# A fused attention and gated-MLP block: TensorE without its six leading and four bridging passes of zeros

### Which function is being tuned?

```python
xn = layernorm(x)                                   # no scale, no shift
# attention: 32 query heads of 16, one shared key and value head, causal
q, k, v = xn @ wq, xn @ wk, xn @ wv
s = softmax(causal(q @ k.T / sqrt(16))) @ v @ wo
# gated MLP, hidden 1376, every linear with a low-rank part of rank 16
lin = lambda x, w, a, b: x @ w.T + (x @ a.T) @ b.T * 2.0
g = silu(lin(silu(lin(xn, w1, A1, B1)) * lin(xn, w3, A3, B3), w2, A2, B2))
out = x + s * g
```

### What was edited?

The two counts are set to 0. TensorE then issues neither the zero matmuls ahead of the first transposition nor those between the transpositions of tiles 0 and 1 and the first matmuls on x. A float32 matmul shows in the trace as two passes, so three of 512 columns are six rows and two of 256 columns are four. The tile of zeros is still set to 0, and its semaphore is still waited for.

```diff
-WARM_UP = 3
-
-BRIDGE = 2
+WARM_UP = 0
+
+BRIDGE = 0
 PER_SLOT = 13
```

### Where does the old version spend its time?

One profiled execution on the slowest core, in us unless ns is written; L12 is line 12 of the kernel. 1 busy time (PEld: TensorE's weight loads), 2 busy tenths in 40 slices (PEclk: granted clock), 3 DMA queues, 4 the chain that ended last, 5 costly groups with the idle time before them and its releaser, 6 DMA issues.

```text
span 312.6 us, 7060 instructions
## 1 busy us (share of the span) xinstructions
PE 306.6 (98%) x2585; PEld 240.6 (77%) x2585; DVE 221.1 (71%) x784; ACT 127.5 (41%) x208; POOL 137.5 (44%) x134
## 2 busy tenths in 40 slices
PE   7999999999999999999999999999999999999996
PEld 2977778878777686878779778868778768687885
DVE  7885887955796978398796839898675672553544
ACT  4756425125335351633515162636617355732000
POOL 1637662404316182663414133748878213793000
PEclk9999999999999999999999999999999999999999
DMA  7978591202601522082161007313622000220122
GB/s 228 349 223 128 132 176 60 73 0 57 109 4 65 104 72 67 29 168 70 35 124 48 21 19 122 96 57 81 129 68 71 2 4 3 67 69 0 69 101 102
DMA packets 15690, 26.57 MB, mean 85 GB/s; under 512 B 2308, under 2 KB 3428, under 8 KB 15656
## 3 DMA queue, kind: packets, MB, share of 16 engines
q1 hardware_dynamic: 15656, 26.12, 33.7%
HBM read 16.86 MB, written 2.10 MB: 61 GB/s over the span
## 4 chain that ended last, share of the span: by engine, by line
PE 88%; DVE 5%; SPq 3%; DMA 3%; ACT 1%; issue 1%; DVEq 0%
PE bank L783 34%; PE bank L893 20%; PE bank_pair L861 5%; PE bank_pair L654 4%; PE bank_pair L655 4%; PE bank_pair L656 4%; PE bank_pair L848 3%; PE bank_pair L812 2%; PE bank_pair L845 2%; PE bank_pair L865 2%; PE bank_pair L819 2%; PE bank_pair L687 2%; DMA stack<-qsplit 2%; DVE bank_pair L1224 1%; SPq L571 1%; SPq L587 1%
## 5 line engine op out<-in xcount | busy, mean ns | idle before, releaser
L783 PE MATMUL bank<-xsplit,w 64*128 64x512 f32 x1056 | 139.7, 392 | 0.2 <-DVE g L1208 0.2
L783 PEld LDWEIGHTS bank<-xsplit,w 64*128 64x128 f32 x1056 | 101.5, 185 | 14.0 <-issue 1.1
L1224 DVE CUSTOM_DVE_ANT_0 bank_pair<-bank_pair,mask 128x256 f32<-128x256 f32 (+1 forms) x256 | 82.7, 390 | 20.9 <-PE bank_pair L812 19.9
L1377 POOL TENSOR_SCALAR_AFFINE_SELECT p<-p 128x512 f32<-128x512 f32 (+1 forms) x48 | 38.0, 796 | 73.4 <-ACT p L1052 73.2
L1052 ACT ACTIVATE p<-bank_pair 128x1024 f32<-128x1024 f32 x48 | 48.4, 1026 | 52.1 <-PE bank_pair L845 50.8
L1313 POOL TENSOR_TENSOR w<-raw,w 128x512 fp32r<-128x512 f32 x22 | 28.3, 1292 | 41.2 <-DVE msplit L1236 26.8
L893 PE MATMUL bank<-w,xsplit 64*128 64x512 f32 x336 | 41.9, 390 | 0.3 <-PE bank L893 0.3
L893 PEld LDWEIGHTS bank<-w,xsplit 64*128 64x128 f32 x336 | 32.4, 185 | 6.6 <-issue 1.5
L1224 DVE DVE_READ_ACCUMULATOR2_ANT rowmax<- 128x1 f32 x256 | 35.6, 139 | 0.0
L1034 ACT ACTIVATE g<-bank 128x512 f32<-128x512 f32 x22 | 13.1, 597 | 45.9 <-PE bank L783 36.2
L893 PE MATMUL bank<-w,wq_s 64*128 64x512 f32 x192 | 24.7, 391 | 0.0
(11 more groups left out here) (130 smaller groups left out, 426.9 us busy)
## 6 DMA issues: line engine op xcount, KB each, us to landing
stack<-qsplit SPq DMA_DIRECT2D x48, 128.0 KB, 4.2
raw<-in_w13T SPq DMA_DIRECT2D x22, 256.0 KB, 4.5
raw<-in_w2T SPq DMA_DIRECT2D x11, 256.0 KB, 2.6
g<-in_x SPq DMA_DIRECT2D x8, 256.0 KB, 4.9
raw<-in_xT SPq DMA_DIRECT2D x8, 256.0 KB, 2.8
outT<-p SPq DMA_DIRECT2D x7, 256.0 KB, 2.0
raw<-in_wq SPq DMA_DIRECT2D x4, 256.0 KB, 5.3
stack<-mrow SPq DMA_DIRECT2D x64, 4.0 KB
```

The costliest lines, as they stand in the source:

```text
L783: mm = pe.matmul(bank[2 * half + w][:, :], w13[rows, t % 2, w, w_part, c * P:(c + 1) * P], x_parts(c, half)[m_part][rows], start=not strai ...
L1224: last = nc.vector.tensor_tensor_reduce(out=scores, in0=scores, in1=m, scale=1.0, scalar=-3.0e38, op0=ALU.add, op1=ALU.max, accum_out=out)
L1377: nc.gpsimd.affine_select(out=v, in_=v, compare_op=ALU.is_ge, fill=0.0, base=0, pattern=[[0, nh], [1, P]], channel_multiplier=-1).then_inc ...
```

### What were the times without the change?

| | |
|---|---|
| median of 3 runs | 314.37 us (314.25 to 314.58) |
| profiled execution, own time | 314.39 us |
| its span in the trace | 312.6 us |
| TensorE matmuls (PE) busy | 306.6 us, 98% of the span |
| VectorE / ScalarE / GpSimd busy | 221.1 / 127.5 / 137.5 us |
| share of PE in the chain that ended last | 88% |
| granted TensorE clock, all 40 slices | 9 tenths or more |

### What happened to the run time?

The edit cost 0.66% of the run time.

| | before | after |
|---|---|---|
| median | 314.38 us (4 runs, 314.25 to 314.58) | 316.34 us (4 runs, 315.83 to 317.37) |
| profiled execution, own time | 314.39 us | 316.04 us |
| its span | 312.6 us | 314.3 us |
| PE busy | 306.6 us | 302.8 us |

The ratio is 1.0066, interval 1.0053 to 1.008: slower by 0.66%, about 2.1 us. Both are slower; the size lies between 0.25% and 0.8%.

The account below looks back on a forecast made before the run. TensorE was taken to set the pace from the matmuls on x onward. A start 0.4 us later plus slow matmuls gave 1.8 or 2.8 us; the middle, taken as 2.2 us, gave 316.6 us, range 315.4 to 318.0.

Parts of the forecast that it names:

- Nothing is saved directly: First 9 us: zero passes end at 6.87 us, before the first tile (7.1); ScalarE's cast ends the bridge's gap; removal saves 0.
- The clock: Leading passes (0.89 us per 512 columns) ran near 1.2 GHz, later ones (bridge 0.26 us per 256) at 2.4.
- The start of the matmuls on x: Transpositions at 7.17 us run slower, the second cast ends some 0.4 us later, matmuls begin near 9.5 us.
- How long the level stays low: At least 5.3 us: from 7.17 us it ends at 12.5, or at 14.8 if the gap before 9.5 restarts it.
- the two sums, 1.8 and 2.8 us: Total delay: 1.35 + 0.4 = 1.8 us if low until 12.5 us; 5.3 x 0.45 + 0.4 = 2.8 us if until 14.8.
- A delay is hardly absorbed: TensorE sets the pace after the start and idles only 0.72 us in 240 (60 to 300 us), so the delay stays.
- The rival: Granted clock 1.00 is true, long passes slow for their own reasons, bridge held matmuls back: 314.1 us; chance within 0.2% 0.09.

### Why was the prediction right in its mechanism and where a step missed?

The main cause: with the six leading passes of zeros gone, TensorE meets the transpositions and the first matmuls on x at its lower clock level (1.2 GHz, by the durations). The first matmul on x starts 0.51 us later, the matmuls behind it take 1.59 us more, and 0.4 us of the sum is given back later. Removing those passes alone, with the bridge kept, made the kernel slower by a ratio of 1.0035 (1.0023 to 1.0048); removing the bridge alone gave 0.9995 (0.9985 to 1.0005); removing both gave 1.0066 (1.0053 to 1.008) in one measurement and 1.0039 (1.0025 to 1.0054) in another.

- **Nothing is saved directly.** The prediction said that the leading passes end before the first tile of x is ready, and that the bridge fills a gap whose end ScalarE sets. Right: with the bridge alone removed the first matmul on x started at 9.10 us for 9.13, and the time did not change. The 0.87 us that the chain of the kernel before put on the bridge were not a cost.
- **The clock.** It read from durations per column that the leading passes ran at 1.2 GHz and what followed at 2.4 GHz, against a granted clock shown as 1.00. Right: in the changed kernel eight equal matmuls of 256 columns took 1.91 us at 10.60 and 1.12 us at 14.45, both with a granted clock shown as 1.00, so the level is inferred from durations and no number of the clock shows it. That a mere first use of the instructions is not enough was shown by cutting the six passes to 64 columns each: 315.61 us against 314.48 before, no better than with none and the bridge kept (315.54 us). The Trainium skill (TensorE: Matmul & The Clock Gate, "Part 1: The HAM clock gate") says that the throttled level is the default and that activity releases it; these traces agree, with transpositions at 1.94 us for eight wherever TensorE had idled for 2 us or more before them, and 1.25 us right behind six long passes.
- **The start of the matmuls on x.** 0.4 us later was expected, from slower transpositions and so later casts. That is how it came, but somewhat larger: 0.51 us (9.64 for 9.13), although the first tile was ready 0.15 us earlier in that execution (7.02 for 7.17); counted from the first transposition it is 0.66 us.
- **How long the level stays low.** Taken from the leading passes' 5.3 us, an end at 12.5 or 14.8 us was expected. It was about 13.9 in one trace, between the two, and 15.1 in another of the same kernel, just past the later one: a length read from one trace is only a rough guide. Its price, taken as 0.45 us per us, was too high: 1.59 us over the 4.3 us from 9.64 to 13.9, which is 0.37, and 0.40 in the other trace (2.10 us over 5.3 us). The middle of the two sums, 1.8 and 2.8 us, is 2.3 us and not the 2.2 us taken, which matters little.
- **"A delay is hardly absorbed".** This is the step that missed. It looked at 60 to 300 us, where TensorE idles 0.72 us, and left out 32 to 60 us, where it idles as much, 0.69 us. There the kernel before waits 0.52 us at 32.54 us for a DMA of the queries; in the changed kernel that wait was gone, and the delay shrank from 2.10 us at the first hidden-layer matmul to 1.68 us, in the second trace of the same kernel from 2.76 to 2.14 us. Without this the profiled span would have grown by 2.1 us and not by 1.7. Such a wait need not give way, though. With the leading passes alone removed the queries' DMA came later by as much as TensorE did: the delay was 1.01 us before the wait and 1.00 us behind it, and a second wait for a DMA, of 0.51 us at 39.73 us, brought the span's growth to 1.4 us. Why the transfer kept up in one case and not in the other is not shown.

The range forecast, 315.4 to 318.0 us, thus holds both measurements, 316.34 and 315.84 us. Its middle, 316.6 us or 2.2 us more than before, was a little high, for the profiled pair by about the absorbed 0.4 us. That it lay so near the 2.10 us of the first hidden-layer matmul is in part luck: the start was taken too small and the price too high, and the other trace of the same kernel had 2.76 us there. The rival, that the shown clock is the truth and the time would be 314.1 us, is refuted by the durations above.

What stays open is whether the bridge is worth anything once the leading passes are gone: with the whole bridge the kernel took 315.54 us, and, measured at another time, with half of it 315.49 us against 315.84 us with none, with overlapping intervals. The trace with half a bridge was 1.5 us ahead at the first hidden-layer matmul (20.28 for 21.80) and 0.8 us ahead at the end (313.8 for 314.6).

### What carries over to other kernels?

Useless TensorE work while the engine would wait for its first data can be worth more than it costs: 5.35 us of passes of zeros, ended 0.3 us before the first real instruction, were worth 1.1 to 2.1 us, by the runs without them. Not every such stretch works: six passes of 64 columns, 1.54 us long and with 4.07 us of idling behind them, gave nothing; whether they were too short or ended too early was not separated. A short gap behind it needs no filler if the level is already up (0.71 us of idling cost nothing here). When a delay early on is priced, look for waits for DMA in every later stretch, the next one first: here one of 0.52 us gave way in the changed kernel, and one of 0.51 us moved along in the kernel that kept the bridge.

### What did the runs show of the hardware?

- The granted clock read 1.00 (0.999 in one run's mean) in stretches where equal TensorE instructions took about 1.55 and 1.7 times as long: 1.94 against 1.25 us for eight transpositions, 1.91 against 1.12 us for eight matmuls of 256 columns. In this case the number did not show the lower level.
- The moment at which equal instructions became fast varies between executions and kernels alike: from the first transposition it took about 6.9 and 7.9 us in two traces of the changed kernel, and about 3.6, 4.4 and 6.1 us in three with a bridge and no long leading passes. Leading passes of equal length took 5.35 us in one trace and 4.79 us in another. The Trainium skill (TensorE: Matmul & The Clock Gate, "Part 1: The HAM clock gate") says that the number of slow matmuls of one kernel varies from run to run; these traces agree, with rises that differ by 1.0 us between two executions of the changed kernel.
- A leading stretch of four passes, 3.78 us long, that ended 2.10 us before the transpositions left them slow (1.94 us) in the traced execution, while the one of 4.79 us that ended 0.83 us before them left them fast (1.25 us).
